# The score range pass of a small language-model tower: per-head copies moved to ScalarE, the minimum taken over two tiles in one instruction

## What was changed

Four things change in the range pass, and nothing outside it apart from the width of `rmin` (4 numbers per head, no longer 8).

- PSUM is divided otherwise: two `sps` tiles and two `sdf` tiles, each of two banks, for a pair of query tiles. The sums of a pair (`sps`) and the differences (`sdf`) have buffers of their own. TensorE issues two difference matmuls, then two sum matmuls; the former wait for ScalarE's |difference| of the pair before the previous one (`s_ab`), the latter for the minimum of the pair before the previous one (`s_tn`).
- ScalarE takes the absolute value of two tiles in one instruction of 128x1024.
- VectorE makes the maximum tile by tile, as before (row maxima are needed one by one), into four scratch outputs; the minimum is taken over two tiles at once, 128x1024, into one of two scratch outputs, and one number per pair is kept.
- The copies into `rmax` and `rmin` are made by ScalarE, one head late: those of head h-1 stand behind the fourth |difference| of head h. VectorE waits ahead of head h for the copies of head h-2 (`s_mx`).

```diff
-                            for n in range(TPB):
-                                k = i * 16 + u * 8 + n
-                                pe.wait_ge(s_tn, k + 1)
+                            for n in range(HP):
+                                k = i * 2 * HP + u * HP + n
                                 for c in (1, 0):
...
+                                    pe.wait_ge(s_ab if c else s_tn, k + (1 if c else 3))
+                                    for t in range(2):
+                                        q = (2 * n + t) * P
+                                        ins = pe.matmul((sdf if c else sps)[n % 2][:, t, :], stage[u][:, 0, q:q + P],
+                                                        kpair[u][:, c, :], start=True, stop=True)
+                                    ins.then_inc(s_df if c else s_mm, 1)
...
-                                act.activation(dab[n % 4][:, :], sps[n % 4][:, 1, :], ACT.Abs).then_inc(s_ab, 1)
...
+                    def copied(h, u):
+                        act.wait_ge(s_tx, h * TPB + TPB + 4)
+                        act.wait_ge(s_tn, h * HP + HP + 4)
+                        act.activation(rmax[:, ds(h, 1), :], rx[u][:, :, :], ACT.Copy, scale=0.5).then_inc(s_mx, 1)
+                        act.activation(rmin[:, ds(h, 1), :], rn[u][:, :, :], ACT.Copy, scale=-0.5).then_inc(s_mx, 1)
...
+                                act.activation(dab[n % 4][:, :, :], sdf[n % 2][:, :, :], ACT.Abs).then_inc(s_ab, 1)
+                            if not (first and u == 0):
+                                copied(i * 2 + u - 1, 1 - u)
...
+                            v.wait_ge(s_mx, i * 4 + u * 2 + 2)
...
+                                v.wait_ge(s_ab, k + 3)
+                                v.wait_ge(s_mm, k + 1)
...
+                                v.tensor_tensor_reduce(out=both[n % 2][:, :, :], in0=dab[n % 4][:, :, :], in1=sps[n % 2][:, :, :],
                                                        scale=1.0, scalar=-3e38, op0=ALU.subtract, op1=ALU.max,
...
+                                                       accum_out=rn[u][:, 0, n:n + 1]).then_inc(s_tn, 1)
...
-                            v.tensor_scalar(rmax[:, ds(i * 2 + u, 1), :], rx[u][:, 0:1, :], 0.5, None,
-                                            ALU.mult).then_inc(s_mx, 1)
-                            v.tensor_scalar(rmin[:, ds(i * 2 + u, 1), :], rx[u][:, 1:2, :], -0.5, None,
-                                            ALU.mult).then_inc(s_mx, 1)
```

More of the change, by code:

```diff
@@ L574, in tower_kernel @@
         sbR, _, _ = alloc(stR)
-        rmin = sbR("rmin", [P, BH, TPB], F32)
+        rmin = sbR("rmin", [P, BH, TPB // 2], F32)
         with ExitStack() as st:
@@ L579, in tower_kernel @@
             kpair = [sb4(f"kpair{k}", [HD, 2, N // 2], F16) for k in range(2)]
[L580 to L583, removed]
+            dab = [sb4(f"dab{k}", [P, 2, N // 2], F32) for k in range(4)]
+            sums = [sb4(f"sums{k}", [P, N // 2], F32) for k in range(4)]
+            both = [sb4(f"sums_pair{k}", [P, 2, N // 2], F32) for k in range(2)]
+            rx = [sb4(f"rx{k}", [P, 1, TPB], F32) for k in range(2)]
+            rn = [sb4(f"rn{k}", [P, 1, TPB // 2], F32) for k in range(2)]
+            sps = [ps4(f"sps{k}", [P, 2, N // 2]) for k in range(2)]
+            sdf = [ps4(f"sdf{k}", [P, 2, N // 2]) for k in range(2)]
             s_ld = [sem4(f"s1_loaded{k}") for k in range(2)]
@@ L586, in tower_kernel @@
             s_ldfree = sem4("s1_stage_free")
+            s_df = sem4("s1_differences_made")
             s_mm = sem4("s1_scores")
@@ L589, in tower_kernel @@
             s_tx = sem4("s1_tile_max")
-            s_tn = sem4("s1_tile_min")
+            s_tn = sem4("s1_pair_min")
             s_mx = sem4("s1_copied")
+            HP = TPB // 2
             with nc.Block() as block:
@@ L616, in _ @@
                     pe.sem_inc(s_tn, 4)
+                    pe.sem_inc(s_ab, 2)
                     with pe.Fori(0, BH // 2) as i:
@@ L619, in _ @@
                             pe.wait_ge(s_kp, i * 4 + u * 2 + 2)
-                            for n in range(TPB):
-                                k = i * 16 + u * 8 + n
-                                pe.wait_ge(s_tn, k + 1)
+                            for n in range(HP):
+                                k = i * 2 * HP + u * HP + n
                                 for c in (1, 0):
[L624 to L628, removed]
+                                    pe.wait_ge(s_ab if c else s_tn, k + (1 if c else 3))
[4 more added lines that the diff above has]
+                                    ins.then_inc(s_df if c else s_mm, 1)
+                            pe.wait_ge(s_mm, i * 2 * HP + u * HP + HP)
                             pe.sem_inc(s_ldfree, 1)
@@ L632, in _, with heads @@
                 def _(act):
-                    with act.Fori(0, BH // 2) as i:
-                        for u in range(2):
-                            for n in range(TPB):
-                                act.wait_ge(s_mm, i * 16 + u * 8 + n + 1)
-                                act.activation(dab[n % 4][:, :], sps[n % 4][:, 1, :], ACT.Abs).then_inc(s_ab, 1)
+                    def copied(h, u):
[3 more added lines that the diff above has]
+                        act.activation(rmin[:, ds(h, 1), :], rn[u][:, :, :], ACT.Copy, scale=-0.5).then_inc(s_mx, 1)
+                    def heads(i, first):
+                        for u in range(2):
+                            for n in range(HP):
+                                k = i * 2 * HP + u * HP + n
+                                act.wait_ge(s_df, k + 1)
+                                act.wait_ge(s_tn, k + 1)
+                                act.activation(dab[n % 4][:, :, :], sdf[n % 2][:, :, :], ACT.Abs).then_inc(s_ab, 1)
+                            if not (first and u == 0):
+                                copied(i * 2 + u - 1, 1 - u)
+                    heads(0, True)
+                    with act.Fori(1, BH // 2) as i:
+                        heads(i, False)
+                    copied(BH - 1, 1)
                 @block.vector
@@ L642, in _ @@
                     v.sem_inc(s_tx, 4)
+                    v.sem_inc(s_mx, 4)
                     with v.Fori(0, BH // 2) as i:
                         for u in range(2):
[L645 to L649, removed]
-                                v.wait_ge(s_tn, k + 3)
[L651 to L655, removed]
-                                                       scale=1.0, scalar=-3e38, op0=ALU.subtract, op1=ALU.max,
-                                                       accum_out=rx[u][:, 1, n:n + 1]).then_inc(s_tn, 1)
@@ L658, in _ @@
-                            v.wait_ge(s_tx, i * 16 + u * 8 + 8 + 4)
-                            v.wait_ge(s_tn, i * 16 + u * 8 + 8 + 4)
-                            v.tensor_scalar(rmax[:, ds(i * 2 + u, 1), :], rx[u][:, 0:1, :], 0.5, None,
-                                            ALU.mult).then_inc(s_mx, 1)
-                            v.tensor_scalar(rmin[:, ds(i * 2 + u, 1), :], rx[u][:, 1:2, :], -0.5, None,
-                                            ALU.mult).then_inc(s_mx, 1)
-                    v.wait_ge(s_mx, 2 * BH)
+                            v.wait_ge(s_mx, i * 4 + u * 2 + 2)
@@ new lines, in _ @@
+                            for n in range(HP):
+                                k = i * 2 * HP + u * HP + n
+                                v.wait_ge(s_ab, k + 3)
+                                v.wait_ge(s_mm, k + 1)
+                                v.wait_ge(s_tn, k + 3)
+                                for t in range(2):
+                                    v.wait_ge(s_tx, 2 * k + t + 1)
+                                    v.sem_inc(s_seen, 1)
+                                    v.tensor_tensor_reduce(out=sums[2 * (n % 2) + t][:, :], in0=sps[n % 2][:, t, :], in1=dab[n % 4][:, t, :],
+                                                           scale=1.0, scalar=-3e38, op0=ALU.add, op1=ALU.max,
+                                                           accum_out=rx[u][:, 0, 2 * n + t:2 * n + t + 1]).then_inc(s_tx, 1)
+                                v.tensor_tensor_reduce(out=both[n % 2][:, :, :], in0=dab[n % 4][:, :, :], in1=sps[n % 2][:, :, :],
+                                                       scale=1.0, scalar=-3e38, op0=ALU.subtract, op1=ALU.max,
+                                                       accum_out=rn[u][:, 0, n:n + 1]).then_inc(s_tn, 1)
@@ L669, in tower_kernel @@
+                    v.wait_ge(s_mx, 2 * BH + 4)
         with ExitStack() as st:
```

## The program it belongs to

```
B, N, C, H = 8, 1024, 192, 12          # 96 heads in all, head size hd = 16
attn = einsum('bhnd,bhmd->bhnm', q, k) * hd**-0.5
attn, a_scale = fq_act(attn)           # needs attn.min() and attn.max() over everything
attn = log_int_softmax(attn, a_scale)  # subtracts the maximum of each row
```

## Where the time went without the edit

| | us |
|---|---|
| median of 3 runs | 5685.34 (5682.57 to 5688.09) |
| the profiled execution, its own time | 5685.29 |
| its span in the profile | 5683.6 |
| score range pass (from, to, in the span) | about 595 to 1648 |
| second pass of the attention | about 1670 to 4800 |

### Its profile

The page is one execution under the profiler, slowest core; times in us unless marked ns, Lnnn a source line. Parts: engine busy times, 40 slices in busy tenths (PEclk is TensorE's granted clock), DMA queues, the critical chain, the costliest instruction groups (busy, mean ns, idle before and its releaser), DMA issues. The chain is left out here.

```text
span 5683.6 us, 82677 instructions
## 1 busy us (share of the span) xinstructions
PE 4318.2 (76%) x17294; PEld 1532.6 (27%) x17295; DVE 4793.5 (84%) x12246; ACT 3684.7 (65%) x4307; POOL 775.2 (14%) x949
## 2 busy tenths in 40 slices
PE   1157677777768888888888888888888833699999
PEld 0022100000002222222222222222222212686678
DVE  4682799999989999999999999999999977535555
ACT  1136444444449999999999999999999912211111
POOL 6300122222210000000000000000000000250035
PEclk9986555555555555555555555555555555699999
DMA  3202000000003333333333333333333303422233
GB/s 61 39 1 38 11 6 6 6 6 6 6 12 73 72 73 72 72 73 73 72 73 73 73 71 73 73 73 71 73 73 73 72 6 87 131 70 74 77 93 100
DMA packets 914358, 324.83 MB, mean 57 GB/s; under 512 B 828481, under 2 KB 901282, under 8 KB 914018
## 3 DMA queue, kind: packets, MB, share of 16 engines
q1 hardware_dynamic: 892802, 280.13, 23.4%
q0 software_dynamic: 21504, 44.07, 3.1%
HBM read 64.52 MB, written 58.20 MB: 22 GB/s over the span
## 5 line engine op out<-in xcount | busy, mean ns | idle before, releaser
L890 PE MATMUL rem<-lev,ident 128*128 128x512 f16 x1536 | 942.0, 613 | 453.1 <-ACT sq L926 276.4
L993 DVE SCALAR_TENSOR_TENSOR ex<-sq,sc,pw 128x1024 f32<-128x1024 f32 x768 | 988.2, 1287 | 49.3 <-ACT sq L926 49.3
L624 PE MATMUL sps<-kpair,st 16*128 16x512 f16 x1536 | 780.6, 616 | 282.6 <-DVE rx L655 267.7
L891 PE MATMUL rem<-halv,mident 128*128 128x512 f16 x1536 | 971.8, 633 | 0.0
L951 ACT ACTIVATE lnp<-ex,esum 128x1024 f32<-128x1024 f32 x768 | 882.3, 1149 | 0.0
L926 ACT ACTIVATE sq<-rem,sc 128x1024 f32<-128x1024 f32 x768 | 855.7, 1114 | 23.1 <-PE rem L891 4.0
L638 ACT ACTIVATE dab<-sps 128x512 f32<-128x512 f32 x768 | 458.5, 597 | 604.8 <-PE sps L624 604.8
L900 PE MATMUL scp<-st 16*128 16x512 f16 x1536 | 790.2, 616 | 27.0 <-DMA st<-qk_scr 27.0
L933 ACT ACTIVATE rat<-lnp 128x1024 uint16<-128x1024 f32 x768 | 810.3, 1055 | 0.1
L943 ACT ACTIVATE a<-scp,nbst,sc 128x1024 int16<-128x1024 f32 x480 | 576.2, 1200 | 3.4 <-PE scp L900 3.4
L652 DVE CUSTOM_DVE_ANT_0 sums<-sps,dab 128x512 f32<-128x512 f32 x768 | 525.1, 684 | 22.8 <-ACT dab L638 17.2
(11 more groups left out here) (260 smaller groups left out, 5350.6 us busy)
## 6 DMA issues: line engine op xcount, KB each, us to landing
xs_scr<-zero SPq DMA_DIRECT2D x17, 768.0 KB, 6.7
xr<-xs_scr SPq DMA_DIRECT2D x136, 96.0 KB, 1.9
ys_scr<-yo SPq DMA_DIRECT2D x136, 96.0 KB, 1.6
trb<-rmu SPq DMA_TRANSPOSE x768, 3.1
qk_scr<-qk SPq DMA_DIRECT2D x128, 48.0 KB, 1.7
st<-qk_scr SPq DMA_DIRECT2D x96, 64.0 KB, 2.0
st<-qk_scr POOLq DMA_DIRECT2D x96, 64.0 KB, 2.3
x_scr<-xT SPq DMA_DIRECT2D x16, 384.0 KB, 3.5
```

The lines of the kernel that those rows point to most:

```text
L624: ins = pe.matmul(sps[n % 4][:, c, :], stage[u][:, 0, n * P:(n + 1) * P], kpair[u][:, c, :], start=True, stop=True)
L890: pe.matmul(rem[:, cs], ident16[:, :], lev[m % 4][:, cs], start=True, stop=False)
L891: ins = pe.matmul(rem[:, cs], mident[:, :], halv[m % 4][:, cs], start=False, stop=True)
L993: v.scalar_tensor_tensor(out=ex[m % 2][:, :], in0=sq[m % 2][:, :], scalar=s(KAPPA), in1=pw2[m % 2][:, :].bitcast(BF16), op0=ALU.add, op1=A ...
```

## Forecast, written ahead of the run

VectorE's list was taken to bound the range pass. Terms 29.2 + 114.4 - 0.52 - 0.14 + 0.40 = 143.3 us saved, so 5685.3 - 143.3 = 5542.0 us; the forecast's own range 5535 to 5550, the wider one 5530 to 5575.

## Timing with the edit

The kernel now needs 2.5% less time.

| | before | changed |
|---|---|---|
| median us | 5685.41 (5682.57 to 5688.09, 4 runs) | 5543.08 (5542.54 to 5545.36, 4 runs) |
| ratio | | 0.975, 95% interval 0.9734 to 0.9767 |
| span of the profiled execution | 5683.6 | 5541.0 |

The account below looks back on a forecast made before the run.

Parts of the forecast that it names:

- The bound: Range pass: it lasts as long as VectorE's list, busy 1023 of 1053 us, priced from start to start.
- merged minima: Range pass, VectorE: one minimum over two tiles in place of two saves 0.304 us per head, 29.2 us in all.
- copies with their waits: Boundary between heads on VectorE: moving the copies to ScalarE removes 95 x 1.204 = 114.4 us.
- The unseen wide minimum: VectorE's 1024-wide minimum, shown by no row: 1.143 us to the next start, 1217 ns reported.
- the 1341 ns row: Dearest 1024-wide row, across two PSUM banks; its excess was put on two scalars from memory, 1341 - 118 = 1223.
- The cover: ScalarE hides its work behind VectorE: 4.9 us of 9.45 per head; without that cover, at most 70 us lost.
- The slacks: Time to spare before VectorE's use in the range pass: 1.16 us for sum matmuls, 1.5 for ScalarE's activations.
- The loads: Loads and GpSimd's key pairs for the next head in the range pass: ready with 4.9 us to spare.
- The ends: Start and end of the range pass: +0.52 us, +0.14 us, and -0.40 us for the shorter reduction of `rmin`.
- the explanation of the boundary: Between heads on VectorE, 1.19 us: wait for its own result 0.31, maxima copy 0.81, slow through meeting GpSimd.
- The slower rival: Sum matmuls start only after the previous pair ends on VectorE: 1.20 us idle per pair, 461 us, 6003; 3%.
- The rival of copies that are waited for: Head boundaries: VectorE still waits for ScalarE's copies, about 1.0 of 1.2 us stays, 5542 + 96 = 5638; 4%.

## Afterwards

### Why the prediction was right, and where it wasn't

**The bound.** VectorE's list, start to start: right. Both terms were tested by themselves: merged minima 29.2 forecast, 28.8 by the traces and 29.0 by the times; copies with their waits 114.4 forecast, 113.9 and 114.6.

**The unseen wide minimum.** Taken as 1.143 us start to start: 1.14 in the timeline. So a value near the low end of the bounds was right, and the two banks cost nothing that shows. That the excess of the 1341 ns row is its two scalars stays argued from the rows of 768 elements; no run tried it. The wide minimum's reported duration was put at 1217 ns and is 1225, but maxima rose alike, from 684 to 695.

**The cover.** ScalarE's wide activation was put at 1.114 us from the nearest row and takes 1.024, the copies at 0.21 and take 0.20. The copies were estimated to be done over 3 us ahead of the wait for them; in the trace the copies of head h - 2 end at 905.57 and VectorE begins head h, two pairs after the one at 904.65, at 909.38, 3.8 us later. The slacks differ from the forecast, and none is used up. For ScalarE's activations 1.5 us were forecast inside a head, and it is 1.65 (end at 905.37, use at 907.02). The one for head h's first pair ends at 908.28, 1.1 us ahead of its use. At every second head's end, where TensorE's loop ends as well, it is 0.7 us (918.12 against 918.84). The sum matmuls for it start at 907.16; at 1.32 us to VectorE, as measured above, they are there 0.9 us ahead and not 1.16, and 0.65 at the ends of TensorE's loop (start at 916.87). The loads have room too: GpSimd has the next head's key pairs ready at 910.66, and TensorE's first matmuls with them start at 916.04.

**The ends.** The start was put at +0.52 us; from TensorE's first matmul to the first maximum are 2.54 us in place of 1.96, +0.58. At the end +0.14 was forecast and the gap ahead of the first reduction shrank from 1.13 to 1.03. The 0.40 us of the shorter reduction were not gained: 5.96 us lie between the start of the first reduction and the next group in both kernels. These errors are 0.1 to 0.4 us each. That the gain is 1 us under the forecast comes mostly from the pair, 2.364 us and not 2.3615, 384 times.

**What failed: the explanation of the boundary.** The sentence "the copy of 8 numbers costs so much because it meets GpSimd" holds for the copy (171 ns without GpSimd), but not for what the boundary costs. At the end of each loop iteration 1.20 us pass even with the fast copy. The prediction's own rows had the sign of it: both show an end of VectorE's loop (they stand ahead of the heads 30 and 28, counted from 0), the copy takes 0.90 us in the earlier trace rows and 0.65 in the earlier trace rows, yet both boundaries are 1.19 us. The sum was safe because it used the measured 1.204 and removed the wait, the copy and GpSimd's share at once. The same sentence made the expectation for short GpSimd instructions three times too large.

That the loop's end costs is shown. Why it does is argued: the sequencer, the part of an engine that goes through its list in order, comes to the branch and the next head's waits only when the wait for the last result is over. Three sizes fit that. With this wait ahead of the branch the loop's end adds 0.46 us; with a wait for fresh copies behind the branch, 0.09 (1.07 against 0.98 us); in the changed kernel, whose waits are over long before, nothing: four heads per iteration give the same range pass, 907.74 and 907.73 us.

**The slower rival's price** was 461 us and is 579: the step "have reached their reader at 1.20" was read on ScalarE, and VectorE, whose wait it is, starts at 1.46 to 1.52. The rival of copies that are waited for was priced at 96 us and measured at 97.

### What to carry to other kernels

Price instructions from start to start, not by their reported duration, and price a boundary by the rows from the last useful start to the next one: several causes can hide behind each other there, and removing one of them alone may return a third of what its row shows. A wait of an engine for its own last result can cost more than the wait: ahead of a loop's end it was 0.46 us more here. Hand such a small epilogue to an idle engine and read it one round later, as waiting for it at once loses nearly all of the gain. After any change of an unrolled list, compare the packets of the instruction queue, and "issue" in stages that were not touched. Two experiments may hide a difference of some us between their chips; a stage's length in the trace shows the term more sharply.

### What the runs showed of the hardware that I had not expected

- A VectorE loop can cost 165 us more (3%) with the same instructions, while they are fetched again: 259 packets of some 8 KB in place of 28, five more per iteration, and idle times of up to 2.7 us at "issue". Filler of 64 instructions cured it.
- Two matmuls at the granted clock of 0.50 are seen by VectorE 1.32 us after their start where its wait is a row ahead of the instruction, and 1.06 us after by ScalarE.
- The reported duration of the same 512-wide form is 684, 695 or 749 ns in three kernels, at one and the same distance of 0.61 us between starts.
- The releaser named for a late instruction can be one that isn't the cause: "ACT dab" at the end of VectorE's loop, which moved with that loop and not with ScalarE's, and "issue" in three quarters of the waits for TensorE's late sums.
